# Own buffers for the last rows' bf16 copies, a fourth place for input chunks, and key/value products by halves, in an attention and feed-forward layer

**Profile.** The page is one execution under the profiler, slowest core; times in us unless marked ns, Lnnn a source line. Parts: engine busy times, 40 slices in busy tenths (PEclk is TensorE's granted clock), DMA queues, the critical chain, the costliest instruction groups (busy, mean ns, idle before and its releaser), DMA issues.

```text
span 4131.2 us, 59895 instructions; the slowest of 8 cores (4114.3 to 4131.2 us)
## 1 busy us (share of the span) xinstructions
PE 4051.1 (98%) x24730; PEld 2120.4 (51%) x25216; DVE 682.3 (17%) x1319; ACT 1249.7 (30%) x1330; POOL 178.1 (4%) x312
## 2 busy tenths in 40 slices
PE   8999999999999989999999999999999999999999
PEld 4466666666666534444444444444444444444444
DVE  1211112121212210110110120041011011011004
ACT  0049999999999410000000000011000000000001
POOL 1000000000000000000000000000000000000000
PEclk9999999999999999999999999999999999999999
DMA  9332221131131485434343444448444444343434
GB/s 161 54 57 47 46 69 56 41 88 42 54 76 41 106 189 122 82 72 82 72 79 74 79 75 77 76 99 217 73 81 74 80 73 81 72 81 72 82 72 123
DMA packets 119771, 340.50 MB, mean 82 GB/s; under 512 B 75856, under 2 KB 75856, under 8 KB 85072
## 3 DMA queue, kind: packets, MB, share of 16 engines
q0 software_dynamic: 38208, 244.34, 32.4%
q1 hardware_dynamic: 81296, 92.30, 7.5%
HBM read 505.41 MB, written 50.33 MB: 135 GB/s over the span
## 4 chain that ended last, share of the span: by engine, by line
PE 95%; DMA 2%; issue 1%; SPq 1%; ACT 0%; DVE 0%; POOL 0%; DVEq 0%; ACTq 0%; another core or an unknown queue 0%; POOLq 0%
PE ho L370 9%; PE stB L313 6%; PE stA L313 5%; PE stA L489 5%; PE stB L489 5%; PE hoC L489 5%; PE stA L494 5%; PE ho L494 5%; PE wop L494 5%; PE stB L494 5%; PE ho L489 5%; PE stA L515 5%; PE stB L515 5%; PE ho L515 5%; PE wop L406 3%; PE hoC L381 3%
## 5 line engine op out<-in xcount | busy, mean ns | idle before, releaser
L370 PEld LDWEIGHTS ho<-KV,PX 128*128 128x128 bf16 x6144 | 433.6, 98 | 242.5 <-issue 0.3
L532 ACT ACTIVATE PX<-stA 128x1024 bf16<-128x1024 f32 x512 | 524.3, 1024 | 59.9 <-PE stA L313 33.7
L532 ACT ACTIVATE PX<-stB 128x1024 bf16<-128x1024 f32 x512 | 523.9, 1023 | 39.7 <-PE stB L313 20.0
L370 PE MATMUL ho<-KV,PX 128*128 128x129 bf16 x6144 | 516.9, 220 | 2.1 <-ACT PX L532 0.2
L555 ACT ACTIVATE SR<-stA 128x512 f32<-128x512 f32 x64 | 38.2, 597 | 1053.3 <-PE stA L489 1053.2
L313 PE MATMUL stB<-QHY,KV 128*128 128x512 bf16 x1023 | 304.1, 378 | 4.8
L313 PE MATMUL stA<-QHY,KV 128*128 128x512 bf16 x983 | 295.5, 379 | 5.2 <-DVE KV L605 1.4
L381 PE MATMUL hoC<-KV,PX 128*128 128x129 bf16 x2048 | 254.5, 221 | 0.0
L489 PE MATMUL stA<-QHY,PX 128*128 128x512 bf16 x1003 | 232.5, 382 | 21.0 <-DVE KV L708 19.7
L406 PE MATMUL wop<-WB,QHY 128*128 128x512 bf16 x641 | 235.3, 377 | 0.9
L489 PE MATMUL hoC<-QHY,PX 128*128 128x512 bf16 x1006 | 230.5, 379 | 0.9
(11 more groups left out here) (143 smaller groups left out, 3663.8 us busy)
## 6 DMA issues: line engine op xcount, KB each, us to landing
PX<-wf_h POOLq DMA_DIRECT2D x192, 1024.0 KB, 8.9
PX<-xn_h SPq DMA_DIRECT2D x16, 1024.0 KB, 10.1
y1f_hbm<-PX SPq DMA_DIRECT2D x16, 1024.0 KB, 6.8
WB<-y1f_hbm SPq DMA_DIRECT2D x16, 1024.0 KB, 37.6
y_h<-WB SPq DMA_DIRECT2D x15, 1024.0 KB, 6.1
PX<-xt_h POOLq DMA_DIRECT2D x14, 1024.0 KB, 21.0
WB<-wq_h POOLq DMA_DIRECT2D x16, 512.0 KB, 42.7
WB<-wo_h POOLq DMA_DIRECT2D x16, 512.0 KB, 5.6
```

What stands on the lines that cost most here:

```text
L370: e.matmul(ho2[idx % 2][:, qt * 129:(qt + 1) * 129], pt_ap(gp, sub, qt), vn_ap(t), start=(t == 0 and qt == 0), stop=(t == 31), skip_group_ ...
L532: e.activation(PX[:, (gp % PSLOT) * 1024:(gp % PSLOT + 1) * 1024], st2[p % 2][:, :], AF.Exp, scale=SCALE).then_inc(S["s_exp"], 1)
```

**Timings so far.**

- three timed runs: 4128.94, 4694.44, 4815.14 us
- profiled execution: 4132.72 us, span of its slowest core (core 4) 4131.2 us
- spans of the 8 cores: 4114.3 to 4131.2 us
- TensorE busy: 4051.1 us, 98% of the span
- ScalarE busy: 1249.7 us, 30%
- VectorE busy: 682.3 us, 17%
- TensorE waits for input chunks, all: 23.3 us in 7 waits, longest 12.7 us
- TensorE waits for the first gated tile: 19.7 us in 1 wait

**Computes.**

```python
# x: (4, 4096, 2048); Wq, Wo: (2048, 2048); Wk, Wv: (2048, 128); 16 heads of 128
Q = (x @ Wq).reshape(b, s, 16, 128)
K = x @ Wk            # one key head and one value head for all 16 heads
V = x @ Wv
scores = einsum('bshd,btd->bhst', Q, K) / sqrt(128)
attn = softmax(scores)
x = layernorm(x + einsum('bhst,btd->bshd', attn, V).reshape(b, s, 2048) @ Wo)
gate, up = x @ w_gate.T, x @ w_up.T             # 8192 hidden
x = layernorm(x + (silu(gate) * up) @ w_down.T)
```

**Change tried.**

- Chunk 7 gets a place of its own, in the columns of QHY that the queries of the last 512 rows fill later, and is loaded behind chunks 1 and 4; chunks 5, 3 and 6 take the places of chunks 1, 4 and 2.
- From the second chunk on, key and value products alternate by halves of the chunk, each half behind its own load. The waits for the last chunk's copies stand at the products that need them.
- The bf16 copies of rows 12 to 15 go to four separate parts of KV, which are free when the attention is done. The gated tiles that overwrite these parts wait for the four stores.
- The stores of rows 12 to 15 stand in the queue ahead of the 32 transposed reads of rows 8 to 15; the 16 reads of rows 8 to 11 stood ahead of row 12's store.
- The value tiles lie 160 elements (320 bytes) apart, before 130 (260 bytes).

```diff
@@ -17,7 +17,7 @@
 NB = 4
 NPAIR = 1024
 PSLOT = 10
-VW = 130
+VW = 160
 Q3_AT = 5
 RING = 4
 NUNIT = 96
@@ -26,14 +26,17 @@
 MAGIC = 1597463007.0
 
 CHUNKS = [0, 1, 4, 2, 5, 3, 6, 7]
+LOADS = [1, 4, 7, 2, 5, 3, 6]
+SLOT = {0: 0, 1: 1, 4: 2, 2: 0, 5: 1, 3: 2, 6: 0, 7: 3}
+USE = {1: 1, 4: 1, 7: 1, 2: 1, 5: 2, 3: 2, 6: 2}
 
...
@@ -134,6 +137,8 @@
         silub = (SR[:, :], RC[:, :])
 
         def xc(slot, i):
+            if slot == 3:
+                return QHY[:, i * 2048 + 1536:(i + 1) * 2048]
             return PX[:, slot * 8192 + i * 512: slot * 8192 + (i + 1) * 512]
 
         def wkv(i, v):
@@ -163,6 +168,9 @@
             return PXf[:, o + a:o + b]
 
         Y1B = PX[:, 26624:28672]
+
+        def y1k(k):
+            return KV[:, k * 2048:(k + 1) * 2048]
 
         def unit(n, a, b):
             o = (n % RING) * 4096
@@ -189,19 +197,20 @@
             for f in range(16):
                 e.dma_start(WB[:, f * 2048:(f + 1) * 2048],
                             wq_h[f * 128:(f + 1) * 128, :]).then_inc(S["d_wq%d" % f], 16)
-            for ci, c in enumerate(CHUNKS):
-                slot = ci % 3
-                if ci == 0:
-                    continue
-                if ci >= 3:
-                    if CHUNKS[ci - 3] < 3:
-                        e.wait_ge(S["s_q"], 16 * (CHUNKS[ci - 3] + 1))
+            for c in LOADS:
+                slot = SLOT[c]
+                if c in (2, 5, 6):
+                    e.wait_ge(S["s_q"], {2: 16, 5: 32, 6: 48}[c])
+                if c == 3:
+                    e.wait_ge(S["s_v"], 3)
+                for hf in range(2):
+                    src = xt_h[c * 128:(c + 1) * 128, hf * 4096:(hf + 1) * 4096]
+                    if slot == 3:
+                        dst = AP(QHY, hf * 16384 + 1536, [[32768, 128], [2048, 8], [1, 512]])
+                        src = src.rearrange("p (i n) -> p i n", i=8)
                     else:
-                        e.wait_ge(S["s_v"], ci - 2)
-                for hf in range(2):
-                    e.dma_start(PX[:, slot * 8192 + hf * 4096: slot * 8192 + (hf + 1) * 4096],
-                                xt_h[c * 128:(c + 1) * 128, hf * 4096:(hf + 1) * 4096]
-                                ).then_inc(S["d_xt%d%d" % (slot, hf)], 16)
+                        dst = PX[:, slot * 8192 + hf * 4096: slot * 8192 + (hf + 1) * 4096]
+                    e.dma_start(dst, src).then_inc(S["d_xt%d%d" % (slot, hf)], 16)
             for idx in range(64):
                 e.wait_ge(S["s_hn"], 2 * (idx + 1))
                 e.dma_start(AP(ho_hbm, idx * 65536, [[128, 128], [16384, 4], [1, 128]]),
@@ -247,12 +256,18 @@
             for row in range(4):
                 e.dma_start(r1(row, 0, 2048), xn_h[row * 128:(row + 1) * 128, :]
                             ).then_inc(S["d_x%d" % row], 16)
-            for row in range(16):
+            def turn_rows(b):
+                for i in range(KT):
+                    e.dma_start(qhy(i, b * 512, (b + 1) * 512),
+                                y1b_hbm[b * 512:(b + 1) * 512, i * 128:(i + 1) * 128],
+                                transpose=True).then_inc(S["d_y1T%d" % b], 16)
+
+            for row in range(12):
                 if row == 0:
                     turn_heads(16, 21)
                 elif row < 11:
                     turn_heads(17 + 4 * row, 21 + 4 * row)
-                elif row == 11:
+                else:
                     turn_heads(61, 64)
                 e.wait_ge(S["s_y1"], row + 1)
                 e.dma_start(y1f_hbm[row * 128:(row + 1) * 128, :], r1(row, 0, 2048)
@@ -260,17 +275,28 @@
                 e.wait_ge(S["s_y1b"], row + 1)
                 e.dma_start(y1b_hbm[row * 128:(row + 1) * 128, :], Y1B
                             ).then_inc(S["d_y1b"], 16)
-                if 1 <= row and row + 3 < 16:
+                if row >= 1:
                     e.wait_ge(S["d_y1f%d" % ((row - 1) % 4)], 16 * ((row - 1) // 4 + 1))
                     e.dma_start(r1(row + 3, 0, 2048), xn_h[(row + 3) * 128:(row + 4) * 128, :]
                                 ).then_inc(S["d_x%d" % ((row + 3) % 4)], 16)
-                if row % 4 == 3:
-                    b = row // 4
+                if row in (3, 7):
                     e.wait_ge(S["d_y1b"], 16 * (row + 1))
-                    for i in range(KT):
-                        e.dma_start(qhy(i, b * 512, (b + 1) * 512),
-                                    y1b_hbm[b * 512:(b + 1) * 512, i * 128:(i + 1) * 128],
-                                    transpose=True).then_inc(S["d_y1T%d" % b], 16)
+                    turn_rows(row // 4)
+            e.wait_ge(S["d_y1f3"], 48)
+            e.dma_start(r1(15, 0, 2048), xn_h[15 * 128:16 * 128, :]).then_inc(S["d_x3"], 16)
+            for k in range(4):
+                row = 12 + k
+                e.wait_ge(S["s_y1b"], row + 1)
+                e.dma_start(y1b_hbm[row * 128:(row + 1) * 128, :], y1k(k)
+                            ).then_inc(S["d_yk%d" % k], 16)
+                e.wait_ge(S["s_y1"], row + 1)
+                e.dma_start(y1f_hbm[row * 128:(row + 1) * 128, :], r1(row, 0, 2048)
+                            ).then_inc(S["d_y1f%d" % k], 16)
+            e.wait_ge(S["d_y1b"], 16 * 12)
+            turn_rows(2)
+            for k in range(4):
+                e.wait_ge(S["d_yk%d" % k], 16)
+            turn_rows(3)
             e.wait_ge(S["s_wo"], 48 + 16)
             for k in range(4):
                 e.wait_ge(S["d_y1f%d" % k], 64)
@@ -315,35 +341,44 @@
                 mm.then_inc(S["s_st"], 1)
 
             e.wait_ge(S["d_wk"], 16)
+            def k_mm(slot, i):
+                mm = e.matmul(ho0[:, :], wkv(i, 0), xc(slot, i),
+                              start=(i == 0), stop=(i == KT - 1))
+                if i == KT - 1:
+                    mm.then_inc(S["s_k"], 1)
+
+            def v_mm(slot, i):
+                for j in range(4):
+                    mm = e.matmul(ho1[:, j * 128:(j + 1) * 128],
+                                  xc(slot, i)[:, j * 128:(j + 1) * 128], wkv(i, 1),
+                                  start=(i == 0 and j == 0), stop=(i == KT - 1),
+                                  skip_group_check=True)
+                if i == KT - 1:
+                    mm.then_inc(S["s_v"], 1)
+
             for ci, c in enumerate(CHUNKS):
-                slot = ci % 3
-                if ci >= 1:
-                    e.wait_ge(S["s_kf"], ci)
-                for i in range(KT):
-                    if ci == 0:
+                slot = SLOT[c]
+                if ci == 0:
+                    for i in range(KT):
                         if i % 4 == 0:
                             e.wait_ge(S["d_xa%d" % (i // 4)], 16)
-                    elif i % 8 == 0:
-                        e.wait_ge(S["d_xt%d%d" % (slot, i // 8)],
-                                  16 * (ci // 3 + (1 if slot else 0)))
-                    mm = e.matmul(ho0[:, :], wkv(i, 0), xc(slot, i),
-                                  start=(i == 0), stop=(i == KT - 1))
-                mm.then_inc(S["s_k"], 1)
-                if ci == 7:
-                    e.wait_ge(S["s_qf"], 48)
-                    for gp in range(2):
-                        qk(gp)
-                if ci == 0:
+                        k_mm(slot, i)
                     e.wait_ge(S["d_wv"], 16)
-                if ci >= 1:
+                    for i in range(KT):
+                        v_mm(slot, i)
+                else:
+                    e.wait_ge(S["s_kf"], ci)
                     e.wait_ge(S["s_vn"], ci)
-                for i in range(KT):
-                    for j in range(4):
-                        mm = e.matmul(ho1[:, j * 128:(j + 1) * 128],
-                                      xc(slot, i)[:, j * 128:(j + 1) * 128], wkv(i, 1),
-                                      start=(i == 0 and j == 0), stop=(i == KT - 1),
-                                      skip_group_check=True)
-                mm.then_inc(S["s_v"], 1)
+                    for hf in range(2):
+                        e.wait_ge(S["d_xt%d%d" % (slot, hf)], 16 * USE[c])
+                        if ci == 7 and hf == 1:
+                            e.wait_ge(S["s_qf"], 48)
+                            for gp in range(2):
+                                qk(gp)
+                        for i in range(8 * hf, 8 * hf + 8):
+                            k_mm(slot, i)
+                        for i in range(8 * hf, 8 * hf + 8):
+                            v_mm(slot, i)
                 if c < 3:
                     for f in range(16):
                         gq = c * 16 + f
@@ -356,14 +391,16 @@
                                           start=(i == 0), stop=(i == KT - 1))
                         mm.then_inc(S["s_q"], 1)
 
-            e.wait_ge(S["s_kf"], 8)
-            e.wait_ge(S["s_vn"], 8)
             e.wait_ge(S["s_init"], 1)
 
             def pv_main(gp):
                 idx, p = divmod(gp, 16)
                 if p == 0 and idx >= 2:
```

(14 more changed lines are left out.)

**Estimate beforehand.** TensorE, 98% busy, was taken to bound the kernel nearly everywhere. Chunks 11 us, attention nothing and end of the projection 23 us made 34 us off 4132.7, about 4098, lowered to 4096 us for faster earlier runs; range 4080 to 4111.

**After the run.** Change in run time: -0.75%.

The changed kernel takes 4098.72 us (median of 6 runs, 4098.26 to 4098.85). Its ratio to the kernel before is 0.9925, with a 95% interval of 0.9905 to 0.9944: 0.75% faster, some 31 us. For the kernel before that counts its undisturbed executions, 4128.94 and 4130.64 us; those of 4660 us and more had one half of the chip, or both, at a lower clock and are no measure of the change. The profiled executions are 4132.72 and 4098.81 us.

A forecast was written before the change was run, and what follows sets the result against it.

The forecast's parts named there:

- The size of the term for the end of the projection: End of the projection: all of TensorE's 19.73 us wait goes, with about 3 us of slow clock; 23 us.
- The reason given for it: End of the projection: ScalarE waits 18.81 us for row 14's store from the single buffer; own buffers finish row 15 near 1460 us.
- The term for the chunks: Last chunks before the attention: with chunk 7 loaded long before, the attention starts about 11 us earlier.
- three chunks follow each other in 7.02 us each: Last chunks: three undisturbed chunks and two first score pairs need 21.1 + 0.9 us from 225.55, ending at 247.5 us.
- The allowance of 1 us for that chunk: Last chunks: chunk 6 is still requested when chunk 2 is done; 1 us allowed for its second half.
- The term for the attention: Attention, spacing of the value tiles: nothing counted as gain.
- the argument that every group of six value products shows the same 0.34 us: Attention: tiles start at different offsets at 260 bytes, yet every group takes 0.34 us, so no gain is counted.
- The ceiling of 25 us: Attention: at most 3 ns for each of 8192 value products, 25 us, could come from the spacing.
- The rival: First feed-forward weights: 32 transposes issued together delay loads beyond the ring of four, giving back all 34 us, 4131 us.
- took off some 2 us: Total: faster runs of the kernel before lie some us below the profiled one, so about 4098 became 4096 us.

**Why the prediction came out in its total, and which of its steps failed.**

**The main cause** of the 31 us is the end of the output projection, 21 to 22 us of them (ratio 0.9948 with that alone set right). In the kernel before, 16 transposed reads stood in SyncE's queue ahead of the store of row 12's bf16 copy, which therefore left 20.8 us after it was ready, and the next row needed the same buffer. ScalarE, which computes the first silu only after row 15, was done at 1492.16 us, and TensorE stood for 19.73 us. With the stores put ahead of the reads (which also lets row 15's input load leave earlier) and nothing else changed the kernel took 4109.0 to 4109.7 us, against 4129.8 to 4132.4 us for the kernel before on the same chip; with four separate buffers and nothing else changed, 4109.1 and 4109.2 us. Each alone removes the whole wait. Of the other 9 to 10 us, 4.2 us are the spacing's, shown by putting it back alone, and some 5 us are left for the chunks.

**The size of the term for the end of the projection** held. The prediction counted 19.7 us of wait and 3 us of slow clock after it; the stretch gave 20.0 and 2.6 us. The granted clock was 0.56 between 1495 and 1502 us in the kernel before, mostly the lower of its two levels, after TensorE had stood idle, 1.00 from 1502 us on, and it stays at 1.00 from 1436 to 1500 us in the kernel after. The Trainium skill, "TensorE: Matmul & The Clock Gate", section "What's actually happening", says that idleness halves TensorE's clock and sustained work restores it; this trace agrees, with six products of 512 columns in 2.72 us on return, where 16 take 3.62 us at full clock.

**The reason given for it** was only half of it. The prediction blamed the single buffer and expected the four buffers to free ScalarE. They do, but with the single buffer kept and the queue reordered, each row waited only 3.5 to 5.4 us for a store and row 15 was done at 1460.4 us, 14 us before TensorE would have run out of banks. The prediction read the wait of row 15 for row 14's store, 18.81 us, and not the 24.96 us that row 13 had waited for row 12's, behind which the reads show. Row 14's own store stood behind no reads; it was slow in landing, and with the order put right it held the buffer for some 8 us. Why is open.

**The term for the chunks was too large**: 11 us predicted, 7.3 us measured on the slowest core (4.1 to 8.5 us over the eight cores). The step that failed is the one that let three chunks follow each other in 7.02 us each. With key and value products alternating by halves, both banks of a chunk are finished at its very end, and the next chunk's first product waits for VectorE's copies, 1.26, 1.26 and 1.42 us at the last three chunks and 1.05 us once earlier, 5.0 us together. With all key products of a chunk ahead of its value products, as before, each copy is covered by the other kind of product. Put back to that order, with the fourth place kept, the kernel took 4095.7 and 4095.9 us against 4098.3 to 4098.9 us: the halves cost about 3 us. The rest of the 5.0 us is a wait for chunk 6 that the halves had covered, between nothing and 2.24 us by core. The allowance of 1 us for that chunk stood in the wrong place: with the halves nothing waited for it.

**The term for the attention was too small**: nothing predicted, 4.0 us measured. The step that failed is the argument that every group of six value products shows the same 0.34 us, so that the offset of a tile does not matter. Every such group holds three products with the first tile of a pair and three with the second, and the effect lies in the second: at 260 bytes the fourth product takes 60.8 ns where all take 56.7 ns at 320 bytes. So all groups look alike, and in a row of six, where one digit is 10 ns, the difference is lost. Over the attention it is 4.14 us in 63 groups of 16 pairs, 4.1 ns for each pair, or 0.51 ns for each of its eight products on average. With the spacing alone put back to 260 bytes the changed kernel took 4102.93 us, 4.2 us more. The ceiling of 25 us in the prediction took all of the 3 ns above the columns for the spacing's; most of them stay at 320 bytes. The Trainium skill, "TensorE: Matmul & The Clock Gate", section "Wait — 56ns, not 53.3ns?", gives about 2.5 ns on top of the columns for each product at full clock; this case's rows agree with it, 57 ns for 129 columns, for which the columns alone would be 54, at either spacing.

**The rival did not happen.** The prediction feared that the 32 transposed reads of rows 8 to 15, now issued together, would delay the feed-forward weights by more than their ring hides, and give back all of the gain. The reads went out from 1447.55 us on, beside the first weights (they kept the queue busy for 62.5 us), and TensorE waited for no weight unit in the whole feed-forward part.

So the total, 34 us predicted and 33.9 us found between the two profiled executions, came out by luck: two errors of about 4 us, one on either side, cancelled. Over all runs the gain is some 31 us, as the profiled execution of the kernel before was 2 to 4 us above its other runs, and the time of 4096 us was 2.7 us too low: the prediction took off some 2 us because the kernel before had faster runs than its profiled one, but the six runs of the changed kernel lie within 0.6 us of each other.

**What to carry to other kernels.**

When an engine waits for a store, compare when the data were ready with when the store left its queue. Transfers that nobody needs soon, here 22 us of transposed reads, belong behind those that give a buffer back; reordering them can be worth as much as new buffers, and here the two gains do not add.

Alternating two products over halves of an input lets late data in sooner but takes away the cover of the copies between them: count both before choosing. And an effect below a row's last digit is to be looked for over many repetitions, not in one row.

**What the runs showed of the hardware beyond what was expected.**

The spacing of the moving operand's tiles, 320 bytes in place of 260, shortened a product of 129 bf16 columns by 0.51 ns in about 57 on average, evenly over the attention (63 groups: 1109.69 against 1113.84 us). Each product reads one tile, 129 elements in a row, so the spacing acts through the address at which a tile starts. At 260 bytes every second tile starts, counted from the first, at a multiple of 4 bytes that is no multiple of 8; its first product took 60.8 ns and its second 55.8 ns in each of the 16 pairs of a group, while the tiles at multiples of 8 bytes took 56.6 to 56.7 ns, as all do at 320 bytes. Only these two spacings were run, so which multiple is needed is not shown.

The wait for the gated tile fell into two classes of cores in the kernel before: 18.1 to 20.1 us on cores 0, 3, 4 and 6, and 6.2 to 8.3 us on the other four. The stores went with them: row 15's copy waited 17.9 to 19.1 us for row 14's store on the first four, 12.6 to 13.6 us on the others. Why the stores of one class took longer is open. With the wait gone the spans of the eight cores lie within 2.4 us, before within 16.9 us.
